# Routing of tiles 0 to 11 inside the last batch of the second attention

**Profile.** The page is one execution under the profiler, slowest core; times in us unless marked ns, Lnnn a source line. Parts: engine busy times, 40 slices in busy tenths (PEclk is TensorE's granted clock), DMA queues, the critical chain, the costliest instruction groups (busy, mean ns, idle before and its releaser), DMA issues. The chain is left out here.

```text
span 1356.8 us, 22777 instructions
## 1 busy us (share of the span) xinstructions
PE 1010.7 (74%) x6816; PEld 689.6 (51%) x6816; DVE 758.9 (56%) x2362; ACT 578.6 (43%) x1068; POOL 437.6 (32%) x469
## 2 busy tenths in 40 slices
PE   4798998996555889991669859869695455999970
PEld 2344554554332778881435625536354233788860
DVE  4656465644664466662795662733804662666547
ACT  2465565663540344441416617337163520444440
POOL 1312121310477255565201102002000674455660
PEclk8787798977567899996788979989986676999995
DMA  9999990003122434433400023000003223444428
GB/s 364 414 414 414 414 384 2 1 1 127 55 104 100 123 119 142 144 111 116 164 2 3 1 100 160 1 3 0 2 3 130 84 108 105 128 131 138 145 57 309
DMA packets 71731, 180.53 MB, mean 133 GB/s; under 512 B 12002, under 2 KB 41650, under 8 KB 70844
## 3 DMA queue, kind: packets, MB, share of 16 engines
q1 hardware_dynamic: 56264, 145.08, 29.2%
q0 software_dynamic: 15360, 34.13, 7.1%
HBM read 73.56 MB, written 113.97 MB: 138 GB/s over the span
## 5 line engine op out<-in xcount | busy, mean ns | idle before, releaser
L541 ACT ACTIVATE s_a_sb<-ps 128x1024 f32<-128x1024 f32 x96 | 84.4, 881 | 93.2 <-PE ps L714 93.2
L1744 POOL DMA_INDIRECT results<-rows_mix_a_sb,toi_mix_a_sb x96 | 94.7, 987 | 89.8 <-ACT rows_mix_a_sb L1681 71.1
L1744 POOL DMA_INDIRECT results<-rows_mix_b_sb,toi_mix_b_sb x96 | 95.4, 994 | 86.6 <-ACT rows_mix_b_sb L1681 68.0
L714 PE MATMUL ps<-qT_a_sb,kT_a_sb 32*128 32x256 f32 (+1 forms) x768 | 108.3, 405 | 9.0 <-ACT kT_a_sb L593 5.5
L1200 ACT ACTIVATE pr_b_sb<-ps 128x1024 f32<-128x1024 f32 x96 | 84.2, 882 | 64.5 <-PE ps L1323 52.6
L863 DVE TENSOR_TENSOR pr_a_sb<-s_a_sb 128x1024 f32<-128x1024 f32 x64 | 61.6, 962 | 85.6 <-POOL s_a_sb L504 78.7
L504 POOL TENSOR_SCALAR_AFFINE_SELECT s_a_sb<-s_a_sb 128x512 f32<-128x512 f32 x64 | 50.1, 783 | 167.8 <-ACT s_a_sb L541 167.5
L1460 DVE TENSOR_REDUCE nm_b_sb<-ps 128x2 f32<-128x256 f32 (+3 forms) x128 | 94.6, 816 | 1.4 <-PE ps L1298 1.1
L1634 PE MATMUL ps<-Wgu_sb,xT_mix_a_sb 128*128 x384 | 94.2, 390 | 0.0
L714 PEld LDWEIGHTS ps<-qT_a_sb,kT_a_sb 32*128 32x128 f32 x768 | 68.2, 207 | 50.3 <-issue 35.2
L1114 POOL TENSOR_TENSOR qk_b_sb<-qk_b_sb,stk_b_sb 128x512 f32<-128x512 f32 x16 | 19.0, 1185 | 230.1 <-ACT stk_b_sb L1171 230.0
(11 more groups left out here) (364 smaller groups left out, 2348.0 us busy)
## 6 DMA issues: line engine op xcount, KB each, us to landing
dispatched<-wqkv_a_sb SPq DMA_DIRECT2D x4, 16896.0 KB, 94.6
Wgu_sb<-gate_up SPq DMA_DIRECT2D x2, 8448.0 KB, 51.3
xs_mix_a_sb<-dispatched SPq DMA_DIRECT2D x96, 132.0 KB
xs_mix_b_sb<-dispatched SPq DMA_DIRECT2D x96, 132.0 KB
Wgu_sb<-results SPq DMA_DIRECT2D x8, 1024.0 KB, 13.5
Wd_mix_a_sb<-down SPq DMA_DIRECT2D x1, 4224.0 KB, 13.5
Wd_mix_b_sb<-down SPq DMA_DIRECT2D x1, 4224.0 KB
xT_all_mix_b_sb<-results SPq DMA_DIRECT2D x8, 512.0 KB, 6.6
```

What stands on the lines that cost most here:

```text
L541: act.activation(s2[:, u % 3, :, 0:w], scores[u % 2][:, :, 0:w], ACT.Square).then_inc(s_read, 1)
L714: mm = pe.matmul(scores[u % 2][:, i, 0:w], kT[r:r + 32, b % 2, chunk, i % 2, mt * P:(mt + 1) * P], qT[r:r + 32, b % 2, chunk, qc * 256 + o ...
L1744: pool.indirect_dma_start(y_d, CLS(ap=toi[:, p % RING, i:i + 1], axis=0), ys[:, p % RING, i, :], None, bounds_check=NRES - 1, oob_is_err=F ...
```

**Old kernel.**

| what | value |
|---|---|
| median of three executions | 1356.07 us (1354.28 to 1365.26) |
| the profiled execution's own time | 1358.45 us |
| its span | 1356.8 us |
| TensorE (PE) matmul busy | 1010.7 us, 74% of the span |
| VectorE (DVE) busy | 758.9 us, 56% |
| ScalarE (ACT) busy | 578.6 us, 43% |
| GpSimd (POOL) busy | 437.6 us, 32% |
| mean granted TensorE clock | 0.842 |
| chain that ended last, by engine | PE 11%, POOL 5%, issue 3%, DVE 2% |
| of it, the dispatches of the second experts stage (L365) | 5% |

**Task.**

```python
# attention b, on the layer norm of x
att = einsum('bhtd,bhsd->bhts', q, k) / sqrt(hd) + causal_mask
x = x + merge_heads(softmax(att) @ v) @ Wo.T
# mixture of experts, on the layer norm of x: 32 experts, 4 for each token
logits = flat @ router_w.T
scores = sqrt(softplus(logits))
_, idx = top_k(scores + expert_bias, 4)
topv = scores at idx, divided by its sum
out = sum over idx of topv * clamped_swiglu(flat, wg, wu, wd) + clamped_swiglu(flat, shared weights)
```

**Change tried.** The routing of the second experts stage begins inside the last batch of attention b, on batches 0 to 2 (tiles 0 to 11), whose values are final by then. All three chunks are normalised and scored there, two of them are placed, and GpSimd issues 22 of the 64 dispatches after its own last work in attention. The steps are put at fixed units of the 24 (the lists TURN_AT to POS_AT). The experts stage then begins with the last chunk, whose tiles go first through the shared expert (ORDER), issues the other 42 dispatches, and runs the shared expert behind the routing in place of between its chunks. The buffers of the routing and of the shared expert share one arena with buffers that attention b uses only to prepare a batch. The first experts stage keeps its order.

```diff
+ARENA = 2 * 3 * D + 2 * D + TJ * QK + TJ * H * KS + TJ * D
+SCORED, PLACED, EARLY = 3, 2, 22
...
+            if arena is not None:
+                return arena.take(shape, dt)
...
-        wqkv = buf("wqkv", [P, 2, 3 * D])
+        wqkv = arena.take([P, 2, 3 * D])
...
-        xn = buf("xn", [P, D])
-        xT = buf("xT", [P, 2, P])
-        qk = buf("qk", [P, TJ, QK])
-        stk = buf("stk", [P, TJ, 2, H, KS], BF16)
-        v_next = buf("v_next", [P, TJ, D])
+        xn = arena.take([P, D])
+        xT = arena.take([P, 2, P])
+        qk = arena.take([P, TJ, QK])
+        stk = arena.take([P, TJ, 2, H, KS], BF16)
+        v_next = arena.take([P, TJ, D])
...
+        p_xr = ps[:, 6, :].rearrange("p (i c n) -> p i c n", i=2, c=2)
...
+        TURN_AT, KEEP_AT = [0, 0, 4, 6, 13, 15], [0, 0, 4, 7, 14, 16]
+        LOGIT_AT, EXP_AT, ONE_AT = [2, 8, 17], [3, 9, 19], [4, 10, 20]
+        LOG_AT, SOFT_AT, TOP_AT = [4, 10], [5, 11], [6, 14]
+        RANK_AT, TAKE_AT, POS_AT = [11, 16], [12, 17], [13, 18]
...
+                if b == NB - 1:
+                    sp.wait_ge(stK_psum, TJ * NB)
+                    sp.wait_ge(vs_ready, NB)
+                    r.load(sp)
...
+            pool.wait_ge(stK_psum, TJ * NB)
+            pool.wait_ge(vs_ready, NB)
+            r.clear(pool)
+            for k in range(EARLY):
+                r.send(pool, k // (TJ * K), k % (TJ * K))
...
+            def keep_pair(k):
+
+                act.wait_ge(xr_psum, k + 1)
+                wait(act, r.lg_psum, TJ * (k // 2))
+                act.activation(xr[:, k % 2], p_xr, ACT.Copy).then_inc(xr_ready, 1)
+
+            def route(u):
+
+                for q in at(u, EXP_AT[:SCORED]):
+                    r.exponent(act, q)
+                for q in at(u, LOG_AT[:PLACED]):
+                    r.logarithm(act, q)
+                for k in at(u, KEEP_AT[:2 * SCORED]):
+                    keep_pair(k)
+                for q in at(u, LOG_AT[:PLACED]):
+                    r.root(act, q)
+                for q in at(u, TAKE_AT[:PLACED]):
+                    r.take_ranks(act, q)
+
             def turn(b, more):
                 act.wait_ge(nmT_psum, b + 1)
                 act.activation(nmT[:, :], miscb[0:3 * H, 0:T], ACT.Copy).then_inc(nmT_ready, 1)
+                if not more:
+                    for q in range(SCORED):
+                        r.deviation(act, q)
+                    route(0)
...
+                if not more and SCORED > PLACED:
+                    r.logarithm(act, PLACED)
...
+                if not more and SCORED > PLACED:
+                    r.root(act, PLACED)
...
+            def turn_pair(k):
+
+                t = 2 * k
+                pe.wait_ge(r.xn_ready, t + 2)
+                wait(pe, xr_ready, k)
+                for i in range(2):
+                    for c in range(2):
+                        mm = pe.transpose(p_xr[:, i, c, :], r.rows[:, t + i, c * P:(c + 1) * P], ident)
+                mm.then_inc(xr_psum, 1)
+
+            def logits(q, placed):
+
+                wait(pe, r.lg_ready, 2 * q)
+                wait(pe, r.rank_ready, placed)
+                pe.wait_ge(xr_ready, 2 * q + 2)
+                for j in range(TJ):
+                    r.logit(pe, TJ * q + j, xr[:, j // 2, j % 2])
+
+            def route(u):
+
+                if u == LOGIT_AT[0]:
+                    pe.wait_ge(r.in_ready, 32)
+                for k in at(u, TURN_AT[:2 * SCORED]):
+                    turn_pair(k)
+                for q in at(u, LOGIT_AT[:SCORED]):
+                    logits(q, len([w for w in RANK_AT[:PLACED] if w < u]))
+                for q in at(u, RANK_AT[:PLACED]):
+                    wait(pe, r.lg_ready, 2 * len([w for w in LOGIT_AT[:SCORED] if w <= u]))
+                    wait(pe, r.rank_ready, q)
+                    r.ranks(pe, q)
...
                 pe.wait_ge(m_read, NMB * b + NMB)
+                if not more:
+                    route(0)
                 pe.wait_ge(max_rows, 16 * b + 16)
...
+            def norm(q):
+
+                r.invert(v, q)
+                for t in range(TJ * q, TJ * q + TJ):
+                    r.standardise(v, t)
+
+            def route(u):
+
+                for q in at(u, ONE_AT[:SCORED]):
+                    r.one_more(v, q)
+                for q in at(u, SOFT_AT[:PLACED]):
+                    r.softplus(v, q)
+                for q in at(u, TOP_AT[:PLACED]):
+                    r.top_experts(v, q)
+                for q in at(u, POS_AT[:PLACED]):
+                    r.positions(v, q)
...
+                if not more:
+                    for q in range(SCORED):
+                        for t in range(TJ * q, TJ * q + TJ):
+                            r.tile_stats(v, t)
+                        r.variance(v, q)
+                        if q >= 1:
+                            norm(q - 1)
+                    norm(SCORED - 1)
+                    v.wait_ge(r.in_ready, 32)
+                    v.wait_ge(r.zeroed, 2)
...
+                    if not more:
+                        if j == 0 and SCORED > PLACED:
+                            r.softplus(v, PLACED)
+                        if j >= 1:
+                            v.wait_ge(x_added, TJ * b + j)
+                            r.tile_stats(v, TJ * b + j - 1)
+                if not more:
+                    v.wait_ge(x_added, TJ * b + TJ)
+                    r.tile_stats(v, TJ * b + TJ - 1)
+                    r.variance(v, b)
...
+        ORDER = [NB - 1, *range(NB - 1)] if routed else list(range(NB))
...
-            for q in range(NB):
-                for i in range(r.chunks[q][1] * K):
-                    r.send(pool, q, i)
+            for k in range(EARLY if routed else 0, NT * K):
+                r.send(pool, k // (TJ * K), k % (TJ * K))
...
+            if routed:
+                last = NB - 1
+                r.deviation(act, last)
+                for i in range(TJ):
+                    keep_tile(act, i)
+                for q in range(PLACED, last):
+                    if q >= SCORED:
+                        r.logarithm(act, q)
+                        r.root(act, q)
+                    r.take_ranks(act, q)
+                r.exponent(act, last)
+                r.logarithm(act, last)
+                r.root(act, last)
+                for i in range(TJ, 2 * TJ):
+                    keep_tile(act, i)
+                sigmoid_shared(0)
+                r.take_ranks(act, last)
+                for b in range(1, NB):
+                    if b + 1 < NB:
+                        for i in range(TJ * (b + 1), TJ * (b + 2)):
+                            keep_tile(act, i)
+                    sigmoid_shared(b)
...
+            if routed:
+                last = NB - 1
+                for i in range(TJ):
+                    turn_tile(pe, i)
+                for q in range(PLACED, last):
+                    pe.wait_ge(r.lg_ready, 2 * last)
+                    wait(pe, r.rank_ready, q)
+                    r.ranks(pe, q)
+                logits(pe, last)
+                for i in range(TJ, 2 * TJ):
+                    turn_tile(pe, i)
+                shared_up(pe, 0)
+                pe.wait_ge(r.lg_ready, 2 * NB)
+                wait(pe, r.rank_ready, last)
+                r.ranks(pe, last)
+                for b in range(1, NB):
+                    if b + 1 < NB:
+                        for i in range(TJ * (b + 1), TJ * (b + 2)):
+                            turn_tile(pe, i)
+                    shared_up(pe, b)
+                    if b == 1:
+                        spread_plan()
+                    shared_down(pe, b - 1)
+                shared_down(pe, NB - 1)
...
+            if routed:
+                last = NB - 1
+                r.invert(v, last)
+                for t in range(TJ * last, NT):
+                    r.standardise(v, t)
+                for q in range(PLACED, last):
+                    if q >= SCORED:
+                        r.softplus(v, q)
+                    r.top_experts(v, q)
+                    r.positions(v, q)
+                r.one_more(v, last)
+                r.softplus(v, last)
+                r.top_experts(v, last)
+                shared_hidden(0)
+                r.positions(v, last)
+                make_plan()
+                shared_hidden(1)
+                take_plan()
+                shared_add(0)
+                for b in range(2, NB):
+                    shared_hidden(b)
+                    shared_add(b - 1)
+                shared_add(NB - 1)
...
-        nc.clear_and_free_semaphores(attention_b(nc, sb, y_d, wqkv_b, wout_b))
+        words = buf("words", [P, ARENA])
+        arena = Arena(words)
+        r = Routing(nc, ctx, sb, xs_d, "mix_b", arena)
+        xr = Arena(words, arena.at).take([P, 2, 2, 2, P])
+        nc.clear_and_free_semaphores(attention_b(nc, sb, y_d, wqkv_b, wout_b, r, Arena(words), xr))
         nc.all_engine_barrier()
```

(139 more changed lines are left out.)

22 lines of the change are left out of this document (14 added, 8 removed).

**Forecast.** The prediction took GpSimd's dispatches to bound the kernel where the change acts. About 50 us off the experts stage and 18 us onto the last attention batch gave -32 us: 1324 us, range 1304 to 1345 us.

**Outcome.** New time over old: 0.9891, so faster.

The changed kernel takes 1345.92 us (median of four executions, 1339.92 to 1347.96); the kernel before 1360.66 us (median of four). The ratio is 0.9891 with a 95% interval of 0.9854 to 0.9929: 10 to 20 us faster, 15 us in the middle. The forecast was 32 us.

A forecast was written before the change was run, and what follows sets the result against it.

The forecast's parts named there:

- The gain, forecast as 50 us: Second experts stage: 42 dispatches left, about 53 us in place of 108.7 us, less two allowances of 3 us; removes about 50 us.
- a row at 1132.75 us: Chain of waits of the kernel before: taken as the last dispatch's start, with the first expert transposes at 1146.62 us.
- its sum of 108.7 us: Kernel before, from the start of the second experts stage to the last dispatch: 62.1 + 46.6 us.
- the 6 us that were allowed for waits: Experts stage: 3 us for GpSimd awaiting tiles 8 to 15, 3 us for shared expert and plan ending after the dispatches.
- I estimate a batch longer by 18 us: Last attention batch: moved routing is paid in part there, since little of TensorE's and ScalarE's time is free; 18 us longer.
- 5.2 us of logits: Last attention batch, TensorE: twenty-four moved logit matmuls at the rows' mean, about 5.2 us.
- 6 us of transposes: Last attention batch, TensorE: 24 moved transposes at the rows' mean, about 6 us.
- 9 us of table loads: Last attention batch, ScalarE: some seven table loads of 1.28 us, 9 us, with attention's exponentials waiting in order behind them.
- the wait for the first norms: Last attention batch: a wait before the first scores, given no size of its own.
- The strongest way to the other side: Last batch: in-order queues of VectorE, ScalarE, TensorE couple; batch grows over 50 us, experts stage starts no earlier; about 1362 us.

**Why the prediction was right in kind and wrong in size.**

**Measured.** The kernel got 1.1% faster (0.9891, 0.9854 to 0.9929; 1345.92 us against 1360.66 us), where 32 us, to 1324 us, were forecast with a range of 1304 to 1345 us. The main cause of the outcome: the second experts stage reached its first expert tile 47.2 us earlier (67.9 us after its start instead of 115.1 us), and the last attention batch took 29.9 us longer (78.9 us instead of 49.0 us). With all the dispatches put back into the experts stage, and the routing left in attention, that stage took 89.8 us and the kernel was 0.5% slower than before: 21.9 of the 47.2 us are the 22 early dispatches, the rest is the routing latency ahead of the first dispatch.

**The gain, forecast as 50 us, was right** (47.2 us). The forecast took GpSimd's dispatches as the bound, one in 1.27 us, with 42 of 64 left in the stage. They came every 1.27 us in most rows and every 1.32 us on average, none waited for positions, and the last one started 54.7 us into the stage instead of 108.4 us. (The forecast read a row at 1132.75 us as the last dispatch of the kernel before; it was the fifth from the end, but its sum of 108.7 us does not rest on that row.) Of the 6 us that were allowed for waits, none went to GpSimd waiting for tiles 8 to 15 and 6.5 us to the shared expert, which now ends the stage.

**The step that failed was "I estimate a batch longer by 18 us".** It measured 29.9 us. The two profiles gave 17.3 us for the change in place of 32; of what is missing 11.9 us are the batch and 2.8 us the stage (the medians gave 14.7 us). The forecast added up what the moved work occupies: 5.2 us of logits, 6 us of transposes, 9 us of table loads, 20 us in all. In the batch TensorE had 8.3 us more work, counted at the full clock, and 11.7 us more idle time: 20.0 us, so these terms came out right together. In part that is luck, since there were 48 logit matmuls in the rows where 24 were priced and ten table loads where seven were, and since the idle time holds 1.5 us of the wait for the first norms, which was named but not counted, and 1.5 us behind the last exponential, most of it for the statistics of the last tile. The term that was put at nothing is TensorE's clock: by the estimate that half of the time busy at 1.2 GHz is lost, it cost 10.0 us more than before (rounded, 1.3 us ahead of the first exponential, 5.7 us among the 24 steps of scores, exponentials and weighted values, 2.9 us behind those). After a stop TensorE was often granted 1.2 GHz (3.2 us of waiting behind the first table loads, then 12 us at 1.2 GHz), and then attention's own matmuls took nearly twice as long too (four of its output projection 2.07 us instead of 1.13 us).

**The table loads are the largest single part that a run isolates.** With Copy in place of Ln and Sqrt, which takes six loads of 1.28 us out of the 24 steps (and gives other scores), the batch fell by 7.0 us; the same six loads put into the kernel before, with nothing else moved, made its batch 10.3 us longer and the kernel 1.2% slower. Three buffers of exponentials do not hide a block of 4.3 us on ScalarE: TensorE waited 7.3 us there.

**The clock's part is read, not isolated.** Giving TensorE work in three places where it stood idle kept the clock at 2.4 GHz behind the table loads, but it fell elsewhere: 18.9 us at 1.2 GHz in the 24 steps, against 17.8 us without the filling (the batch took 75.6 us instead of 78.9 us). No run took the lower clock away, and when it rises or falls stays open: with the same waits and the same instructions ahead, TensorE's clock rose 3.6 and 3.8 us after it began to work without a pause in two executions, and 10.9 and 12.6 us after in two others.

**The strongest way to the other side** was that the in-order queues of the engines couple, each step of the routing waiting for the other engines, and the batch grows by over 50 us. They did couple, with a growth of 29.9 us; the gain of the stage covered it.

**What to carry to other kernels.**

Work moved into a stretch that another engine fills has two prices: the time it takes, and the stops it puts into the in-order queues of the engines it visits; count the second from the rows, function by function, with each ScalarE table change as 1.28 us in which everything behind it in the queue waits. Where TensorE's clock is seen to fall after such stops, give that a term and a range of its own: here it was some 10 us, a third of the whole price. When a bound of GpSimd issue is relieved, look for what ends second (here the shared expert, 6.5 us behind) before adding up the whole. And compare stretches between fixed marks of the two traces: here identical stages ahead of the change differed by 12 us between executions, nearly as much as the change brought.

**What the runs showed of the hardware that was not expected.**

- An indirect DMA of 128 rows kept GpSimd busy for 0.96 us and came every 1.27 us in most rows, beside attention's matmuls as well as in the experts stage.
- A load of a ScalarE table took 1283 ns in every row, and the next activation started at once. Ln right after Exp cost a load of its own (in the kernel before, a load at 1041.99 us for Exp and one at 1043.62 us for Ln), though the Trainium skill ("ScalarE: Activation LUTs", section "Table sets: the hidden batching unit") lists one set that has both; no run here shows that set in use.
- The first stages, the same in all seven profiled kernels, were not equally long: the maxima of the last batch came at 979.7 to 991.6 us, and the same matmuls ahead of them (5360 rows) kept TensorE busy for 754.2 to 770.2 us, at a mean granted clock of 0.85 to 0.84.
- TensorE could do 3.0 us more work in the units in the same time (51.6 against 51.7 us) when that work lay where it stood idle.
- TensorE's clock did not rise at the same point of the same work: after the same two waits it stood at 1.2 GHz for 3.6 and 3.8 us of unbroken work in two executions, and for 10.9 and 12.6 us in two others.
